# Three PSUM banks for scores and three for turned probabilities, and the first expert's weights merged after the attention

## What was changed

Score slots and turned slots get three banks each, one for each slot, so that a slot waits for the same slot of the head before it. The bank that was the fourth score bank is now the third bank for turned probabilities; the experts use the same number of banks as before. In the last pass, the folds, merges and high parts of expert 0 move out of the steps to the start of the experts' blocks. The loads for expert 1 are issued at step 10 of the last pass instead of step 4, behind the low-rank factors of expert 0.

```diff
-    s_bank = [... for i in range(4)]
-    t_bank = [... for i in range(2)]
+    s_bank = [... for i in range(3)]
+    t_bank = [... for i in range(3)]
...
                 elif kind == "end" and i == 4:
                     sp.wait_ge(pv_done, 4 * B)
-                    for e in range(2):
-                        for j in range(6):
-                            load_weights(sp, w_all, k, e, j)
-                    for e in range(2):
-                        sp.wait_ge(k.low_clear, e + 1)
-                        load_low(sp, low_d, k, e)
+                    for j in range(6):
+                        load_weights(sp, w_all, k, 0, j)
+                    sp.wait_ge(k.low_clear, 1)
+                    load_low(sp, low_d, k, 0)
+                elif kind == "end" and i == 10:
+                    for j in range(6):
+                        load_weights(sp, w_all, k, 1, j)
+                    sp.wait_ge(k.low_clear, 2)
+                    load_low(sp, low_d, k, 1)
...
 # TensorE, scores
-                if col == 0 and (kind != "first" or n >= 4):
-                    pe.wait_ge(exped, 4 * H * b + 4 * ((n - 4) // 3) + EXPS_AFTER_SLOT[(n - 4) % 3])
+                if col == 0 and (kind != "first" or n >= 3):
+                    pe.wait_ge(exped, 4 * H * b + 4 * (h - 1) + EXPS_AFTER_SLOT[slot])
-                mm = pe.matmul(s_bank[n % 4][:, col:col + w], ...
+                mm = pe.matmul(s_bank[slot][:, col:col + w], ...
 # TensorE, transposes
-                if n >= 2 or kind != "first":
-                    hp, sp_ = (n - 2) // 3, (n - 2) % 3
-                    if sp_ == 0:
-                        pe.wait_ge(pt_dve, H * b + hp + 1)
+                if n >= 3 or kind != "first":
+                    if slot == 0:
+                        pe.wait_ge(pt_dve, H * b + h)
                     else:
-                        pe.wait_ge(pt_act, 2 * H * b + 2 * hp + sp_)
+                        pe.wait_ge(pt_act, 2 * H * b + 2 * (h - 1) + slot)
-                        mm = pe.transpose(t_bank[n % 2][:, col:col + P], ...
+                        mm = pe.transpose(t_bank[slot][:, col:col + P], ...
...
 # TensorE, last pass of the attention
-                if kind == "end" and i == 8:
-                    for j in range(6):
-                        fold(pe, k, 0, j)
 # ScalarE, last pass
-                if kind == "end" and i == 14:
-                    for j in range(6):
-                        split_high(act, nc.scalar, k, 0, j)
 # VectorE, last pass, behind modulate_end
-                        for j in range(6):
-                            merge(dve, v, k, 0, j)
...
 # experts: TensorE, behind the count of the rows
+        for j in range(6):
+            fold(pe, k, 0, j)
 # experts: ScalarE, first
+        for j in range(6):
+            split_high(act, nc.scalar, k, 0, j)
 # experts: VectorE, behind the tile counts, before split_low
+        for j in range(6):
+            merge(dve, v, k, 0, j)
```

More of the change, by code:

```diff
@@ L214, in share_memory @@
     k.goal, k.goal_f = over("goal", [2], I32), over("goal_f", [2, 1])
-    k.h_bank, k.yb, k.turn_bank, k.fold_bank = s_bank, t_bank, y_bank, aux
+    k.h_bank, k.yb, k.turn_bank, k.fold_bank = s_bank + t_bank[2:], t_bank[:2], y_bank, aux
 def expert_signals(k, sem):
@@ L351, in attention @@
     stats0, mv0, var0, rstd0 = (sb(n, [P, TT, w]) for n, w in (("stats_x0", 6), ("mv_x0", 2), ("var_x0", 1), ("rstd_x0", 1)))
-    s_bank = [ctx.enter_context(nc.psum_tensor(f"s_bank{i}", [P, 512], F32)) for i in range(4)]
-    t_bank = [ctx.enter_context(nc.psum_tensor(f"t_bank{i}", [P, 512], F32)) for i in range(2)]
+    s_bank = [ctx.enter_context(nc.psum_tensor(f"s_bank{i}", [P, 512], F32)) for i in range(3)]
+    t_bank = [ctx.enter_context(nc.psum_tensor(f"t_bank{i}", [P, 512], F32)) for i in range(3)]
     y_bank = ctx.enter_context(nc.psum_tensor("y_bank", [P, 512], F32))
@@ L359, in attention @@
     bv_ps = y_bank[:, 2 * KC * B:2 * KC * B + C]
-    row_ps = s_bank[2:4]
+    row_ps = [s_bank[2], t_bank[2]]
     cleared = sem("cleared")
@@ L610, in scores @@
                 n = 3 * h + slot
-                if col == 0 and (kind != "first" or n >= 4):
-                    pe.wait_ge(exped, 4 * H * b + 4 * ((n - 4) // 3) + EXPS_AFTER_SLOT[(n - 4) % 3])
+                if col == 0 and (kind != "first" or n >= 3):
+                    pe.wait_ge(exped, 4 * H * b + 4 * (h - 1) + EXPS_AFTER_SLOT[slot])
                 w = (j + 1) * P
-                mm = pe.matmul(s_bank[n % 4][:, col:col + w], q_st[m][:, hl, j * P:(j + 1) * P],
+                mm = pe.matmul(s_bank[slot][:, col:col + w], q_st[m][:, hl, j * P:(j + 1) * P],
                                k_st[m][:, hl // 2, 0:w], start=True, stop=True)
@@ L635, in transposes @@
                         src = P_AT[j] + st * P
-                        mm = pe.transpose(t_bank[n % 2][:, col:col + P], probs[h % 4][:, src:src + P], k.ident[:])
+                        mm = pe.transpose(t_bank[slot][:, col:col + P], probs[h % 4][:, src:src + P], k.ident[:])
                 mm.then_inc(transposed, 1)
@@ L784, in exps @@
                 act.wait_ge(biased, 4 * H * b + 4 * i + EXPS_AFTER_SLOT[slot])
-                nc.scalar.activation(probs[i % 4][:, P_AT[j]:P_AT[j] + w], s_bank[(3 * i + slot) % 4][:, col:col + w],
+                nc.scalar.activation(probs[i % 4][:, P_AT[j]:P_AT[j] + w], s_bank[slot][:, col:col + w],
                                      ACT.Exp, bias=neg_max[:, i % 4, j:j + 1], scale=-1.0).then_inc(exped, 1)
@@ L793, in copy_transposed @@
             at, w = TR_SLOT[slot]
-            nc.scalar.copy(probs_t[:, h % 8, at:at + w], t_bank[(3 * h + slot) % 2][:, 0:w]).then_inc(pt_act, 1)
+            nc.scalar.copy(probs_t[:, h % 8, at:at + w], t_bank[slot][:, 0:w]).then_inc(pt_act, 1)
         def copy_sums(kind, b, i, p, g):
@@ L1063, in add_bias @@
                 w = (j + 1) * P
-                s = s_bank[(3 * i + slot) % 4][:, col:col + w]
+                s = s_bank[slot][:, col:col + w]
                 if j != 0:
@@ L1077, in copy_transposed @@
             dve.wait_ge(transposed, 3 * H * b + 3 * h + slot + 1)
-            v.tensor_copy(probs_t[:, h % 8, at:at + w], t_bank[(3 * h + slot) % 2][:, 0:w]).then_inc(pt_dve, 1)
+            v.tensor_copy(probs_t[:, h % 8, at:at + w], t_bank[slot][:, 0:w]).then_inc(pt_dve, 1)
         def body(kind, b):
```

## The program it belongs to

```python
qkv = layernorm_modulated(x) @ W_attn + b_attn
att = softmax(where(causal, q @ k.T / sqrt(D) + rel_bias, -inf))      # per batch and head, 512 x 512
x1  = x + gate * (att @ v) @ W_proj + ...
h2  = layernorm_modulated(x1)
p   = top-2 of h2 @ Wg.T, softmax over the two
W_e = W_e + B_e @ A_e                                                 # low-rank part of W1, W3, W2
out = x1 + gate2 * sum over the two experts of p_e * W2_e(silu(W1_e h2) * W3_e h2)
```

## The kernel as it stood

| | before |
|---|---|
| median of 3 runs | 1029.38 us |
| profiled execution, its own time | 1029.02 us |
| its span | 1026.9 us |
| PE busy | 887.9 us (86%) |
| DVE busy | 665.5 us (65%) |
| ACT busy | 614.6 us (60%) |
| attention, 50 to 616 us: PE busy | 510.7 of 566 us |
| last pass and start of the experts, 616 to 690 us: PE busy | 23.8 of 74 us |
| experts, 690 to 1020 us: PE busy | 323.9 of 330 us |

### Its profile

The page is one execution under the profiler, slowest core; times in us unless marked ns, Lnnn a source line. Parts: engine busy times, 40 slices in busy tenths (PEclk is TensorE's granted clock), DMA queues, the critical chain, the costliest instruction groups (busy, mean ns, idle before and its releaser), DMA issues. The chain is left out here.

```text
span 1026.9 us, 22165 instructions
## 1 busy us (share of the span) xinstructions
PE 887.9 (86%) x6666; PEld 717.2 (70%) x6666; DVE 665.5 (65%) x2123; ACT 614.6 (60%) x1414; POOL 396.3 (39%) x402
## 2 busy tenths in 40 slices
PE   6589698998899989989989882349999999999996
PEld 3266475675666656756756661349999999999996
DVE  3687577867767877777778763425655655656553
ACT  2177477767767777776777760224655655555553
POOL 1042312412502423223223133225667667667445
PEclk9799899999999999999999996569999999999999
DMA  7787857646836946756476417456867857756543
GB/s 230 124 206 199 198 113 144 200 101 125 224 99 134 251 81 168 177 123 204 99 143 189 117 55 214 112 183 177 211 141 193 207 116 200 165 138 152 93 91 56
DMA packets 98034, 158.02 MB, mean 154 GB/s; under 512 B 12916, under 2 KB 58741, under 8 KB 97070
## 3 DMA queue, kind: packets, MB, share of 16 engines
q1 hardware_dynamic: 80862, 124.13, 48.7%
q0 software_dynamic: 17104, 33.10, 14.0%
HBM read 104.23 MB, written 65.76 MB: 166 GB/s over the span
## 5 line engine op out<-in xcount | busy, mean ns | idle before, releaser
L785 ACT ACTIVATE probs<-s_bank,neg_max 128x512 f32<-128x512 f32 (+3 forms) x512 | 256.8, 543 | 100.7 <-DVE neg_max L1069 98.8
L1069 DVE CUSTOM_DVE_ANT_0 s_bank<-s_bank,bias_w 128x512 f32<-128x512 f32 (+3 forms) x512 | 240.5, 511 | 13.4 <-PE s_bank L615 12.8
L636 PE MATMUL t_bank<-ident,probs 128*128 128x128 f32 x1280 | 208.5, 278 | 18.4 <-DVE probs_t L1078 10.8
L615 PE MATMUL s_bank<-k_st,q_st 128*128 128x512 f32 (+3 forms) x512 | 171.7, 378 | 30.6 <-DMA k_st<-qk_d 13.2
L636 PEld LDWEIGHTS t_bank<-ident,probs 128*128 128x128 f32 x1280 | 144.2, 142 | 53.3 <-DVE probs_t L1078 20.6
L1355 PE MATMUL s_bank<-x_hi,w_hi 128*128 128x256 f32 x560 | 158.5, 283 | 1.5 <-DVE x_lo L1461 1.5
L1355 PE MATMUL s_bank<-x_lo,w_hi 128*128 128x256 f32 x560 | 159.2, 284 | 0.0
L1355 PE MATMUL s_bank<-x_hi,w_lo 128*128 128x256 f32 x560 | 158.7, 283 | 0.0
L794 ACT COPY probs_t<-t_bank 128x512 f32<-128x512 f32 (+1 forms) x256 | 124.6, 487 | 48.1 <-PE t_bank L636 48.0
L615 PEld LDWEIGHTS s_bank<-k_st,q_st 128*128 128x128 f32 x512 | 87.9, 192 | 73.0 <-ACT probs L785 36.6
L1516 POOL DMA_INDIRECT out_x<-y_sb,goal x70 | 110.3, 1576 | 39.1 <-issue 22.1
(11 more groups left out here) (199 smaller groups left out, 1619.8 us busy)
## 6 DMA issues: line engine op xcount, KB each, us to landing
q_st<-qk_d SPq DMA_DIRECT2D x128, 128.0 KB
k_st<-qk_d SPq DMA_DIRECT2D x128, 128.0 KB, 4.5
rows_d<-pad_d SPq DMA_DIRECT2D x24, 521.0 KB, 6.5
raw<-in_w_all SPq DMA_DIRECT2D x48, 256.0 KB, 3.2
tile_m<-rows_d SPq DMA_DIRECT2D x35, 265.0 KB, 3.3
tile_x<-rows_d SPq DMA_DIRECT2D x36, 256.0 KB, 3.3
qk_d<-part_hi SPq DMA_DIRECT2D x32, 256.0 KB, 4.0
qk_d<-part_lo SPq DMA_DIRECT2D x32, 256.0 KB, 4.7
```

The source lines that it names most:

```text
L615: mm = pe.matmul(s_bank[n % 4][:, col:col + w], q_st[m][:, hl, j * P:(j + 1) * P], k_st[m][:, hl // 2, 0:w], start=True, stop=True)
L636: mm = pe.transpose(t_bank[n % 2][:, col:col + P], probs[h % 4][:, src:src + P], k.ident[:])
L785: nc.scalar.activation(probs[i % 4][:, P_AT[j]:P_AT[j] + w], s_bank[(3 * i + slot) % 4][:, col:col + w], ACT.Exp, bias=neg_max[:, i % 4, j ...
L1069: v.tensor_tensor_reduce(s, s, k.bias_w[:, i, T - w:T], -1.0, BIG, ALU.add, ALU.min, neg_max[:, i % 4, j:j + 1]).then_inc(biased, 1)
```

## Forecast, written ahead of the run

The prediction took TensorE as nearly full in the attention and its instruction order as setting the last pass's end. From 1029.4 us, minus 16 for the last pass plus 5 for the attention gave 1018 us, range 1004 to 1037 us.

## Timing with the edit

The edit cost 7.9% of the run time.

| | before | after |
|---|---|---|
| median | 1029.1 us (4 runs, 1028.26 to 1029.56) | 1112.72 us (4 runs, 1108.38 to 1119.31) |
| ratio, 95% interval | | 1.0786 (1.0736 to 1.0836) |
| profiled execution, its own time; span | 1029.02; 1026.9 us | 1108.38; 1106.3 us |
| attention, slot 0 of the first head to slot 0 of the last | 553.8 us | 646.8 us |
| TensorE busy in it; idle | 500.8; 53.0 us | 541.2; 105.6 us |

The kernel is 83.6 us slower. The last pass gained 15.2 us, the experts are the same, and the attention takes 93.0 us more. (The attention rows are sums over TensorE's instructions in the trace.)

What follows compares the result with a forecast made beforehand.

Steps and rivals of the forecast that it cites:

- about 5 us lost in the attention: Attention: some 18 us gained at the transposes, against 21 us and a little more at router steps lost to score waits.
- The slower way that the prediction named: Attention: score wait costs 48 us, transposes return 9 us; with the last pass's 16 us, 1052 us; chance of slower 0.20.
- The last pass: Last pass: with folds behind the router, transposes of h2 start some 17 us sooner; saving taken as 16 us.
- The size of the loop: Attention steps with q or k projections: loop of 4.9 us against 4.24 us, 0.65 us more in four steps, 21 us.
- A wait alone can be absorbed: Attention: the tighter score wait costs only where a projection closes a loop; no time charged for the wait by itself.
- The gain of the transposes: Attention, TensorE: three turned banks remove the waits ahead of the transposes, at most 18.4 us.

## Afterwards

### Why the prediction was wrong

The prediction said 1018 us: 16 us gained in the last pass, about 5 us lost in the attention. The kernel takes 1112.72 us, against 1029.1 before, and the attention takes 93.0 us more, not 5. The slower way that the prediction named, 1 us lost in each of six steps a batch and half of the transposes' waits regained, has 39 us for the attention and 1052 us in all: the right sign, with the same steps too small.

**The main cause** is the tighter wait of the scores. With three banks a score slot waits for the exponentials of the same slot one head earlier; with four it had one slot more of lead. That wait alone, put into a kernel that keeps four score banks and two turned banks and has the change of the last pass, takes the time from 1012.55 to 1111.92 us, the whole of the loss.

**The last pass: right.** The prediction had the transposes of h2 start some 17 us sooner, since TensorE no longer stands in front of folds that wait for a transfer, and took 16 us. The change of the last pass alone gave 18.5 us by the medians and 16.2 us by the profiled spans, with the interval of its ratio from 0.9797 to 0.9888. The trace shows the transposes 17.1 us nearer to the end of h2.

**The size of the loop: wrong.** The prediction saw that a score, the projection behind it, its copy, the bias and the exponential close a circle, but put 4.9 us on it, in four steps a batch, 0.65 us more each. It did not say what the 4.9 us are added up from, and its own rows give 5.19 us for the step that it looked at, from the score at 400.69 to the end of its exponential at 405.19 + 0.69. In the changed kernel the first two of the four steps, at the start of a batch, come near that: 5.57 and 5.17 us from score to score, against 4.39 and 4.42 before. The later two, with those of the next batch, take 7.34 and 7.08 us against 4.65 and 6.21, and the router steps 7.75 and 5.52 against 5.37 and 4.08. What was left out for the later two is other work that the engines do in order within the circle: in the step with the q projection VectorE also does 1.8 us of statistics for the norm between the projection's copy and the next bias, and in the step with the k projection ScalarE does its part of that norm, 2.07 us, in front of the exponential.

**"A wait alone can be absorbed": wrong.** This was the larger error, and my first theory kept it, since it put the loss on the six steps of a batch with a q or k projection or a router task. Tight waits on slot 0 of the heads behind those steps alone cost 34.2 us; tight waits everywhere else alone cost 88.5 us, though some of those, at slot 1, lie in the same steps. The ten steps of a batch with none of these tasks tell the two apart: they take 38.5 us with only those six waits tight and 45.4 us with all of them tight, 6.9 us more, which over eight batches is some 55 us by estimate. Tight waits without such a task were not absorbed. With TensorE's task of each step moved ahead of slot 0 of the next scores in the changed kernel, 58.2 us of the loss stay; the idle time ahead of slot 0 falls from 74.8 to 33.3 us and that ahead of slot 1 rises from 32.6 to 48.2 us. What the fourth bank gave was lead. It could be read from the trace before: of slot 0 of the heads behind the first in batches 1 to 7, 69 of 105 start before the exponential of the head before them has ended, and of slot 1, 83 of 105. In so many places the fourth bank was in use; on average slot 0 ran ahead by 1.26 us and slot 1 by 0.92 us there. The prediction looked at one such place, whose times give 0.95 us, and let it go.

The Trainium skill, in Perfetto Trace Analysis, section Identifying Performance Opportunities, says that the same gap again and again on the engine that should be full can mean that there is too little SBUF or PSUM for the next tile. This case's trace agrees: the gap ahead of the scores, 102.6 us that end with an exponential, goes with the bank that was taken away.

**The gain of the transposes: counted, but not to be had.** Their 18.4 us of waiting did go, to 0.9 us. But they went as well, to 0.8 us, in the kernel with the tight wait and only two turned banks. A wait that goes because the engine comes later is no gain. The prediction set it off against the loss as if the two were independent.

**The clock: not foreseen.** In the attention about 65 us were granted at 1.2 GHz after the change, 6.8 us before. In one router step TensorE waits 0.45 us for an exponential and starts the router's logits at 528.20; from 529.51 on, within them, it runs 6.8 us at the lower clock. Transposes of the identity in four of the gaps a batch brought the clock back, to 6.8 us at 1.2 GHz, and the time from 1112.72 to 1087.07 us. Of these 25.6 us some 21 lie in the attention by the traces. So a fifth to a quarter of the 100 us is the clock that the waits bring down, and the rest, as far as these runs tell, is waiting.

The Trainium skill, in TensorE: Matmul & The Clock Gate, section A second HAM failure mode: psum-queue depth-cycling, tells of a kernel in which short idle times of TensorE, while it goes round the PSUM banks, let the clock go back and forth. The trace agrees, with about 65 us at the lower level spread over seven of the eight batches.

What stays open: how the 75 to 80 us of waiting divide among slots 0 and 1 and the steps, since waits stand in for each other. No other division of the eight banks was tried, and of other orders of the tasks only the one just told.

### What to carry to other kernels

Before taking a buffer from a ring, look in the trace for the places where the producer starts before the buffer that it would then have to wait for is free; if that is so in most rounds, the buffer is in use as lead, and uneven steps will stop the producer without it. Follow the new wait once round through every instruction that each engine does in order, side tasks included, and do not set waits that vanish elsewhere on the same engine against it. Where two independent changes come in one edit, time them apart: here one was worth 18.5 us and the other cost 100 us.

### What the runs showed of the hardware

TensorE's granted clock answered to waits that come back in each batch: behind gaps of 0.45 to 2.7 us ahead of a score it went to 1.2 GHz in seven of the eight batches, about 65 us of the attention in all, where the kernel before had 6.8 us. Work that no result needs, put in four of those gaps a batch, left 6.8 us at 1.2 GHz and made the kernel 25.6 us faster, some 21 us of it in the attention.
